# GpSimd's output work of a step placed behind the next strip's sum and split, and behind VectorE's transform

**Profiler page.** One profiled execution on the slowest core, in us unless ns is written; L12 is line 12 of the kernel. 1 busy time (PEld: TensorE's weight loads), 2 busy tenths in 40 slices (PEclk: granted clock), 3 DMA queues, 4 the chain that ended last, 5 costly groups with the idle time before them and its releaser, 6 DMA issues.

```text
span 3581.5 us, 131126 instructions
## 1 busy us (share of the span) xinstructions
PE 3396.7 (95%) x48556; PEld 2261.6 (63%) x48556; DVE 2843.6 (79%) x8778; ACT 2836.7 (79%) x6362; POOL 1591.3 (44%) x1928
## 2 busy tenths in 40 slices
PE   4799999999999999999999999999999999999988
PEld 3566666666666666666666666666666666666645
DVE  6588878887887888878878788788888888787776
ACT  2588888888878888888888878788788888888885
POOL 2244444444444444444444444344444444444444
PEclk9999999999999999999999999999999999999999
DMA  6798999989999998998989999899999989989875
GB/s 204 222 261 220 274 234 247 269 226 263 244 243 249 245 259 223 271 238 240 270 221 263 239 248 249 227 258 245 243 248 252 262 220 276 230 216 238 216 187 144
DMA packets 797802, 858.21 MB, mean 240 GB/s; under 512 B 63590, under 2 KB 661300, under 8 KB 797172
## 3 DMA queue, kind: packets, MB, share of 16 engines
q1 hardware_dynamic: 797172, 849.82, 89.6%
HBM read 576.81 MB, written 272.76 MB: 237 GB/s over the span
## 4 chain that ended last, share of the span: by engine, by line
PE 72%; DVE 10%; ACT 9%; issue 5%; SPq 1%; DMA 1%; POOL 0%; ACTq 0%; DVEq 0%; POOLq 0%
PE bank L793 34%; PE bank L756 14%; PE bank L713 3%; PE bank L730 3%; PE bank L731 2%; PE bank L732 2%; PE bank L739 2%; PE bank L740 2%; ACT dr L1014 2%; ACT dr L994 2%; ACT dr L985 2%; DVE tb L1399 2%; PE bank L722 2%; DVE arena L1393 1%; DVE tb L1400 1%
## 5 line engine op out<-in xcount | busy, mean ns | idle before, releaser
L793 PE MATMUL bank<-tb,u 96*32 96x256 f32 x27648 | 1622.5, 383 | 85.2 <-DVE arena L1365 82.0
L793 PEld LDWEIGHTS bank<-tb,u 96*32 96x32 f32 x27648 | 857.3, 109 | 693.9 <-issue 90.6
L1129 POOL TENSOR_TENSOR arena<-arena 64x256 f32<-64x256 f32 x512 | 418.7, 818 | 1481.6 <-ACT arena L971 1396.2
L756 PE MATMUL bank<-arena,cur_w 128*32 128x256 f32 x6144 | 771.9, 386 | 27.7 <-ACT dr L985 13.2
L971 ACT ACTIVATE arena<-bank 64x512 f32<-64x512 f32 x512 | 303.4, 593 | 471.5 <-PE bank L765 469.7
L756 PEld LDWEIGHTS bank<-arena,cur_w 128*32 128x32 f32 x6144 | 368.7, 111 | 304.9 <-issue 62.8
L765 PE MATMUL bank<-arena,cur_freq 101*32 101x256 f32 x4096 | 544.4, 387 | 0.0
L1014 ACT ACTIVATE dr<-bank,b0c 32x256 f32<-32x256 f32 x1024 | 477.9, 467 | 22.2 <-PE bank L756 3.2
L985 ACT ACTIVATE dr<-bank,cur_bf 32x256 f32<-32x256 f32 x1024 | 477.8, 467 | 19.3
L1084 POOL TENSOR_TENSOR arena<-arena 128x1024 f32<-128x1024 f32 (+1 forms) x193 | 462.6, 2397 | 15.1
L994 ACT ACTIVATE dr<-arena 32x256 f32<-32x256 f32 x1024 | 423.9, 414 | 19.1 <-POOL arena L1129 0.8
(11 more groups left out here) (162 smaller groups left out, 6739.4 us busy)
## 6 DMA issues: line engine op xcount, KB each, us to landing
planes<-arena SPq DMA_DIRECT2D x512, 320.0 KB, 4.5
arena<-planes SPq DMA_DIRECT2D x256, 384.0 KB
stat_raw<-in_x SPq DMA_DIRECT2D x182, 512.0 KB, 5.8
arena<-in_x SPq DMA_DIRECT2D x704, 128.0 KB, 4.7
arena<-in_x SPq DMA_DIRECT2D x176, 384.0 KB, 4.9
out<-arena SPq DMA_DIRECT2D x176, 384.0 KB, 4.2
arena<-in_x SPq DMA_DIRECT2D x256, 256.0 KB, 5.2
arena<-planes SPq DMA_DIRECT2D x256, 256.0 KB
```

Of the source, the lines that this page charges most:

```text
L756: last = mm(ps_c0[odd * G:(odd + 1) * G, 0:2 * N], cur_w0[n % 2][:, dw, odd, :], here[:, :, dw:dw + N], start=(dw == 0), stop=(dw == 2))
L793: last = mm(bank[j * G:(j + 1) * G, w * 2 * N:(w + 1) * 2 * N], u2[:, m, dw, third * G:(third + 1) * G], tb[:, g % 2, m, 2 * quarter:2 * q ...
L1129: pool.tensor_tensor(sq[2 * G:4 * G, 0, :], sq[2 * G:4 * G, 0, :], sq[2 * G:4 * G, 1, :], ALU.add).then_inc(sum_sb, 1)
```

**Old kernel.**

| what | before |
|---|---|
| time, median of 3 (lowest to highest) | 3566.75 us (3561.93 to 3567.83) |
| the profiled execution: its time, its span | 3583.25 us, 3581.5 us |
| granted TensorE clock | 0.984 |
| PE busy | 3396.7 us (95%) |
| DVE busy | 2843.6 us (79%) |
| ACT busy | 2836.7 us (79%) |
| POOL busy | 1591.3 us (44%) |
| DMA queue q1, share of 16 engines | 89.6% |
| L1084 `finish` on POOL, 192 times | mean 2403 ns |
| L1074 `combine` on POOL, 192 times | mean 1288 ns |

**Task.**

```python
x_0 = _group_conv(x_0, conv0_w[None] * Y0[..., None, None], conv0_b, 1)
Fre = _frft2d(x_05, _frft_mat(H, alpha), _frft_mat(W, alpha))
...
IFRFT = jnp.abs(_frft2d(Fre_out, _frft_mat(H, -alpha), _frft_mat(W, -alpha))) / (H * W)
fre = jnp.fft.rfft2(x_1)
...
x_1 = jnp.fft.irfft2(jax.lax.complex(mix[:, :C0], mix[:, C0:]), s=(H, W))
out = jnp.concatenate([x_0, IFRFT, x_1], axis=1)
out = jax.lax.conv_general_dilated(out, conv2_w, (1, 1), [(1, 1), (1, 1)], dimension_numbers=('NCHW', 'OIHW', 'NCHW')) + conv2_b[None, :, None, None]
...
x = x + _L0_conv_ref(_gn(x), ...)
```

**Change tried.** GpSimd in step t, t > 0, after sum(t) and split(t+1), now runs the output work that belonged to step t-1 instead of its own, and only once VectorE's `windows(t-1)` is done. The check that the output work of the step before is complete looks back one step more, the last job's `finish` moves behind the loop, and SyncE stores (and loads the residual) one step later.

```diff
@@ -614,17 +614,17 @@
                 if t < 0:
                     return
                 g8, e = s // BATCH, s % BATCH
-                if e == 0:
+                if e == 1:
                     if n > 0 or g8 >= 2:
                         store_pixels(n, g8 - 2, 1)
                     if n > 0 or g8 >= 1:
                         load_residual(n, g8 - 1, 0)
-                if e == 2:
+                if e == 3:
                     if n > 0 or g8 >= 2:
                         store_pixels(n, g8 - 2, 2)
                     if n > 0 or g8 >= 1:
                         load_residual(n, g8 - 1, 1)
-                if e == 5 and (n > 0 or g8 >= 1):
+                if e == 6 and (n > 0 or g8 >= 1):
                     store_pixels(n, g8 - 1, 0)
                     load_residual(n, g8 - 1, 2)
 
@@ -1099,7 +1099,7 @@
 
             def after_output(t):
 
-                what = output_step(t - 1, last=True) if t > 0 else None
+                what = output_step(t - 2, last=True) if t > 1 else None
                 if what is not None:
                     pool.wait_ge(px_sb, summed(what[1]) if what[0] is combine else stored(what[1]))
 
@@ -1131,14 +1131,17 @@
                 pool.wait_ge(sum_sb, done(t))
                 if ahead is not None:
                     split(*ahead)
-                what = output_step(t)
+                what = output_step(t - 1) if t > 0 else None
                 if what is not None:
                     if ahead is not None:
                         pool.wait_ge(xs_sb, done(t + 1 - FIRST))
+                    pool.wait_ge(win_sb, window_done(t - 1))
                     what[0](*what[2])
 
             split(0, 0)
             steps(FIRST, step)
+            pool.wait_ge(px_sb, summed(job_of(NS - 1, BATCHES - 2, 1)))
+            finish(NS - 1, BATCHES - 2, 1)
             for job in range(job_of(NS - 1, BATCHES - 2, 2), job_of(NS, 0, 0)):
                 g, lap = job // JOBS - (NS - 1) * BATCHES, job % JOBS
                 pool.wait_ge(px_sb, stored(job - 1))
```

**Predicted.** TensorE was taken to bound the kernel, VectorE setting the pace for a while where the change acts. 40% of 96 us excess gave 38 us, half reaching the end: about 19 us saved, so 3547 us, range 3512 to 3578.

**Effect.** Change in run time: -1.4%.

| | before | after |
|---|---|---|
| time, median (lowest to highest), 4 runs each | 3567.29 us (3561.93 to 3571.77) | 3519.8 us (3517.12 to 3523.02) |
| ratio to before, 95% interval | | 0.9864 (0.9846 to 0.9882) |
| span of the profiled execution | 3581.5 us | 3515.3 us |
| granted TensorE clock in it | 0.984 | 0.996 |
| DVE busy | 2843.6 us | 2864.2 us |

The change makes the kernel 47.5 us faster. The profiled execution of before is slower than the median of its own runs, so the two spans differ by 66.2 us.

The account below looks back on a forecast made before the run.

Parts of the forecast that it names:

- What bounds the kernel: Whole kernel: TensorE bounds it, VectorE sets the pace for a while where the change acts; input-transform lines hold 2%, 2%, 1%.
- The sum: L1399 and L1400: 41 and 55 us above free duration; output add given 40% of 96 us, half reaching the end: 19 us.
- Which meeting goes: GpSimd's output add (2.48 us) beside VectorE's late L1399 (2.57 us): the change removes that meeting.
- steps in which VectorE is in time: Steps with VectorE on time: the output work's slot is the same as before, one step later, so nothing is gained.
- The factor of one half: Of the 38 us given to the output add, half reaches the end, since these lines stand in the chain: about 19 us.
- Stores, "same bytes, nothing added": SyncE's stores, one step later, use the same bytes; nothing is added but a finish in the tail, hidden beside TensorE's last products.
- The strongest way to the other side: GpSimd waits for a late transform, delaying sum and split; about 1.5 us lost in each of 16 images, giving 3590 us.

**Why the prediction missed the size.**

**The main cause, measured.** In 14 of the 16 images GpSimd's residual add (2.48 us) was running when VectorE, late in the step in which it also makes the next image's mixing weights, came to L1399 or L1400 of the transform of strip 27. L1399 took 2.57 instead of 0.41 us, the folds came later, TensorE stood still for 3.08 us, and in 13 of the 14 its granted clock fell: pairs of matmuls took 0.64 instead of 0.39 us. With one wait added in just this step, nothing else changed, the kernel took 3518.88 us against 3566.94, a ratio of 0.9852; the whole change has 0.9864.

**What bounds the kernel.** The prediction said TensorE, with VectorE setting the pace for a while. Right, and the "while" is mostly a single place: with the change the steps of strips 28 and 29 became 4.1 us shorter together, and an image as a whole 4.0 (means of images 1 to 14). It read the lines of the input transform in the chain as 2%, 2% and 1%; the page has 2% (L1399), 1% (L1393) and 1% (L1400). The sum doesn't use these shares.

**Which meeting goes.** It picked out an output add beside a late transform and said that the wait removes that meeting. Right for strip 27: the transform now ends before GpSimd's work begins, and TensorE's gap went from 3.08 to 0.72 us. Not right for every step: at strips 14 and 30, where a late load delays GpSimd's split, the add now starts inside the following transform (L1402 2.59 us beside it), and these two steps became 0.94 and 1.26 us longer. With the wait alone, work and stores in their old steps, they did not. That steps in which VectorE is in time gain next to nothing from the wait was right too: with the wait in every output step instead of one in 32 the kernel took 3506.94 us against 3518.88, the two intervals (0.98 to 0.9853, 0.9823 to 0.9881) overlap, and images 1 to 14 took 210.9 us each in both.

**The step that failed: the sum.** It took the excess of L1399 and L1400 over their free durations (96 us), gave the output add 40% of it and let half of that reach the end: 19 us. The factor of one half is what failed. The trace of before has 26 instances of the two lines beside the residual add, with 56 us of excess. The 14 of strip 27 hold 30 us of it, and the one wait that removes them made the kernel 48 us faster. So about one and a half times their excess reached the end: TensorE waited behind each of them, and its clock fell behind 13. The excess in total didn't even shrink. By the same arithmetic it is 513 x (537 - 420) + 513 x (398 - 288) = 60 + 56 = 116 us after. Part of it moved to strips 6, 9 and 17, whose steps kept their length, and part to strips 14 and 30, whose steps became longer. The stores put one step later by themselves gave the least VectorE busy time (2796.2 us) and yet 3559.45 us; the change gave the most (2864.2 us) and 3519.8 us. VectorE's time doesn't price this change; TensorE's gap behind one fold does, with what the clock adds.

**The term that was missing: the clock.** The prediction has no such term. TensorE's idle time was not only lost, it was followed by work at half the clock. The 13 runs of before taken beside the experiments had granted clocks of 0.985 to 0.990 of the span, the 4 of after 0.993 to 0.996. Taken at 0.988 and 0.995, what the clock holds back is 0.012 x 3565 = 43 us and 0.005 x 3520 = 18 us: an estimate of 25 of the 47.5 us. In the two traces, images 1 to 14 had 5.4 us each at the half clock before, costing up to 2.7 us, and none after; the idle time of TensorE fell from 5.1 to 3.0 us an image. Both parts together, 4.7 us, are a little more than the 4.0 us saved. No run takes away the drop of the clock and leaves the gap, so the share of the clock stays an estimate.

**Stores, "same bytes, nothing added".** The bytes are the same, but the moment is not free. The split's wait for loads rose from 221.6 to 405.6 us, and the stores moved alone gave 389.5 us. By itself it cost the end nothing in sum: that kernel was 0.9971 of before. The steps of the first strips of the batches became shorter with it, by 1.8 us an image in the kernel after and with the stores moved alone, against 0.5 us with the wait in one step and 0.1 us with it in all. Together with the deferral it costs strips 14 and 30 the 2.2 us an image named above.

**The strongest way to the other side,** GpSimd waiting in order for a late transform and starving ScalarE and TensorE behind it, showed only in small. ScalarE's square roots waited 7.2 us in the whole kernel for GpSimd's sum (L994 for L1129), and TensorE's products of the split channel (L713) waited 20.6 us for the split, against 15.7 us before.

**How the two engines hold each other, and what the clock costs.** The Trainium skill, page "SBUF — State Buffer", section "Who interferes with whom", says that a VectorE instruction with two SBUF inputs contends with a GpSimd instruction that reads SBUF, and that one with at most one SBUF input doesn't contend (outside the two-port modes). By the same page's section "Summary: rules for kernel authors" the second to issue blocks fully until the first has finished. The traces agree. L1399, two SBUF inputs, started 0.19 us into the add and ended 0.28 us after it. The fold L1367 of the kernel with one wait has one input in PSUM; it ran in 0.40 us beside the add.

The Trainium skill, page "TensorE: Matmul & The Clock Gate", section "Terms", prices time at the reduced clock as that time multiplied by the share of pulses not passed. At half rate that gives the 2.7 us for the 5.4 us above, an estimate; the matmul pairs at 0.64 us instead of 0.39 agree in direction, their spans overlapping, and 24 of L793 at 2.79 us against 1.50 come near to double.

**What to carry to other kernels.**

When two engines hold each other back, don't price it by the mean excess of the group. Find the step in which the bounding engine's idle time ends on the late one, count how often it comes, and add what the clock takes after such a gap. One semaphore wait in the one step that matters brought what the reordering of all output work brought (3518.88 against 3519.8 us). A wait for the transform before does not keep a late add out of the transform that is running. When GpSimd has slack, let its long instruction start after VectorE's critical ones rather than whenever its own inputs are ready.

**What the hardware showed that I had not expected.**

- A TensorE gap of 3.08 us was followed by a granted clock of 0.69 and 0.63 in stretches of 5 us. Gaps of 0.72 and 0.92 us in the same step left it at full speed (matmul pairs at 0.39 us); one of 1.99 us, in an image of the kernel with the deferral but not the wait, did not (0.65 us). In the next image of that kernel the same gap left it at full speed, and so did one of 2.84 us in the trace of before, so the length of the gap alone doesn't decide it. In the trace of before, the stretches at half clock came at 341.9, 560.3, 772.0, 990.4, 1205.5, 1420.5 us and so on, behind this gap in 13 of 16 images; in that of after none is left between the first image and the last.
- Moving 384 KB stores and residual loads by one step of 6 to 8 us, with the same bytes, raised the wait of GpSimd's split for another load from 221.6 to 389.5 us, while the kernel's time went down slightly (0.9971).
